# Second expert product of layer 0: from split passes, feature-major, to plain fp32, token-major

## The edit

The second product of layer 0 is computed with the middle as the kept operand and the weights moving, so the output is tokens x 128 features. Both operands stay plain fp32 and the matmuls run in four column tiles of 32 (`columns`). VectorE multiplies the result by the gate, now a scalar per token, and adds it to `acc` in one instruction per tile. The splits of the middle and of the second weights, the spread gates and the final turn are gone. The first weights have three slots instead of two, all raw weights have a place of their own, the middles five slots instead of four. SCORE and the table of filler matmuls (WARM) are new.

```diff
-PROB_SLOTS, STACK_SLOTS = 4, 2
+PROB_SLOTS, STACK_SLOTS = 5, 2
-WEIGHT_SLOTS, RAW_PIECES = 2, 2
+WEIGHT_SLOTS = 3
+OUT_HALVES = 2
 WARM = {
-    ('max', 0, 1, 0, 0, 0): 2, ('max', 0, 1, 1, 3, 0): 2, ('max', 0, 1, 1, 3, 1): 1, ('max', 0, 1, 2, 0, 0): 2,
-    ('expert_half', 0, 0, 6): 2, ('expert_half', 0, 0, 7): 2, ('moe_turn', 0, 1): 1, ('turn', 0, 'y'): 12,
-    ('project', 0, 2, 1): 2, ('max', 0, 2, 1, 1, 0): 1, ('scores', 0, 2, 0, 0, 0): 2, ('out_project', 0, 2): 2
+    ('max', 0, 2, 0, 1, 0): 7, ('max', 0, 1, 1, 2, 1): 5, ('expert_out', 0, 1, 0, 0): 1, ('turn', 0, 'y'): 17,
+    ('max', 0, 0, 3, 1, 0): 2, ('max', 0, 1, 2, 0, 0): 2
 }
...
-        "X": [("expert_split", 0, e, k) for e in range(EXPERTS) for k in range(2)],
-        "O": [step for e in range(EXPERTS) for step in (("expert_half", 0, 0, e), ("expert_out", 0, 0, e, 0))],
+        "O": [("expert_out", b, 0, e, k) for b in range(batch) for e in range(EXPERTS) for k in range(OUT_HALVES)],
...
# VectorE
-                elif kind == "expert_split":
...
-                    eng.tensor_copy(middle_parts[:, 0, some, :], middle[:, some, :]).then_inc(vector_done.sem, 1)
...
                 elif kind == "expert_out" and step[2] == 0:
-                    e = step[3]
+                    e, k = step[3:]
                     eng.wait_ge(values_done.sem, order.done[step])
...
+                    tiles = range(TILES // OUT_HALVES * k, TILES // OUT_HALVES * (k + 1))
+                    for n, t in enumerate(tiles):
+                        after_writer(ACC_TILES[t])
+                        eng.scalar_tensor_tensor(out=acc[:, t, :], in0=one_bank(step)[:, n * P:(n + 1) * P],
+                                                 scalar=gate_of[0][:, t, e:e + 1], in1=acc[:, t, :],
+                                                 op0=ALU.mult, op1=ALU.add).then_inc(vector_done.sem, 1)
...
# TensorE
-                        eng.matmul(dst[:, 1, :], gate_row[:, e, :], gateT_of[0][:, :], start=True, stop=True).then_inc(gates_spread.sem, 1)
...
-                    for f in (2 * half, 2 * half + 1):
-                        ins = split_product(dst[:, 0, :], w_parts[:, e % WEIGHT_SLOTS, 1, :, f, :], middle_parts[:, :, f, :], f == 0, f == 3)
...
+                elif kind == "expert_out" and step[2] == 0:
+                    e, k = step[3:]
+                    eng.wait_ge(outs_loaded[e // (EXPERTS // EXPERT_PIECES)].sem, 16)
+                    eng.wait_ge(probs_ready.sem, order.pair["expert_in", b, 0, e, 1] + 1)
+                    dst = bank(step)
+                    middle = probs[:, order.slot["expert_in", b, 0, e]]
+                    for n, t in enumerate(range(TILES // OUT_HALVES * k, TILES // OUT_HALVES * (k + 1))):
+                        for f in range(QH):
+                            ins = columns(dst[:, n * P:(n + 1) * P], middle[:, f, t * P:(t + 1) * P], expert_w_out[:, e, f, :],
+                                          start=f == n == 0, stop=(n, f) == (TILES // OUT_HALVES - 1, QH - 1))
+                    ins.then_inc(values_done.sem, 1)
```

More of the change, by code:

```diff
@@ L42 @@
 BANKS = 7
-PROB_SLOTS, STACK_SLOTS = 4, 2
+ACC_TILES = tuple(f"acc{t}" for t in range(TILES))
+PROB_SLOTS, STACK_SLOTS = 5, 2
 OWN_TILES = TILES // 2
@@ L115, in chains @@
     ffn = [("stats", 0, "a"), ("norm", 0, "a"), ("turn", 0, "a"), ("route", 0, 0), ("gate_exp", 0, 0),
[L116 removed]
+           ("gate", 0, 0), ("route_turn", 0, 0), ("stats", 0, "y"), ("norm", 0, "y"),
            ("turn", 0, "y"), ("project", 0, 2, 1), ("project", 0, 2, 0), ("second", 0, 2, 1),
@@ L146 @@
 SCORE = """
[L147 to L151, removed]
+AAAAA1CCBLA5A2M2AM5ABKKKAKNCAM2M4A3M4M2A6BA0M2T5M0M2AAM5M2D1M5S0S2M5M0S2AM4T6S0M2M4NVCKM2S0VM4WKM2S4M0S4T6M2M0VM4M2S
+0D6S4M2M0VS4T6VM4S2M0VS4S2S0M5VM2VM5S0M2VS4M0T6S2M4S0VS2M0S4LH6S2VS0S2S4VS0VM4T3VM0S3M5VM0S2VM4S0M2LH6WS0VS4S1VS4T3M
+0LH2WS5FVFS0S2VS5VS0S2F6S4VF1VS5M3FE5FE3E0E5O4F3O6VM3WO1M4S2O0VM0M4WE2E0E4E2O0WT1VS3O2VHWS4S0O3S4S0VO2S0VVS4E2HHE0VV
+HE3E5WO1O5E2O6HE2HO5O0R1E4E2H1O5O6O2FFF4F6G0LF2GGD0I3KM3FM1M5KFI3FM0I5KM2YI0T6M4M2M4S0J3J2S4M0VT6M2VS5M0M2S5M0VS4M2J
+6VVT4S0M2J6S4S0M2VS5VVS0T2S3H2S0VVS4S0G2VVS2G6S4VJ0VVGJ1VJ2H3J6H4
 """
@@ L215, in __init__ @@
         singles = {"turn", "project", "max_turn", "out_project", "route", "route_turn",
-                   "route_bias", "heads_spread", "moe_turn"}
+                   "route_bias", "heads_spread"}
         self.work, self.pair = {}, {}
@@ L241, in __init__ @@
                 self.work[step] = len(self.work)
-            if kind == "expert_out" and step[2] == 0:
-                self.banks[step] = self.banks["expert_half", *step[1:4]]
-            elif kind in ("scores", "expert_in", "max", "expert_half"):
+            if kind in ("scores", "expert_in", "max"):
                 self.banks[step] = [first_bank[step], first_bank[step] + 1]
@@ L263, in __init__ @@
                     free_slots.append((self.slot["scores", *step[1:]], step))
-                elif step[2] == 1 and step[4] == QH - 1:
+                elif step[4] == (OUT_HALVES, QH)[step[2]] - 1:
                     free_slots.append((self.slot["expert_in", *step[1:4]], step))
-            if kind == "expert_split" and step[3] == 1:
-                free_slots.append((self.slot["expert_in", 0, 0, step[2]], step))
             if kind == "scores" and CAUSAL[step[2]] and step[5] == len(score_pairs(*step[2:5:2])) - 1:
@@ L288, in __init__ @@
                 self.act["plain_keys"] = n_act
-            if kind in ("second", "gate_exp", "clear_v", "weight_split", "expert_half") or \
+            if kind in ("second", "gate_exp", "clear_v", "weight_split") or \
                     kind == "project" and step[3] < 2 and step[1:3] in CAST_BY_SCALAR and step != FIRST_QUERIES or \
@@ L294, in __init__ @@
                 self.act[step] = n_act
-            if kind in ("bias", "parts", "own", "stats", "weight_split", "expert_split"):
-                n_pool += {"stats": 2 if step[-1] == "x" else 1, "weight_split": 1 if step[-1] in SHARED_SPLITS else 2, "expert_split": 1, "bias": TILES, "parts": 2, "own": 3}[kind]
+            if kind in ("bias", "parts", "own", "stats", "weight_split"):
+                n_pool += {"stats": 2 if step[-1] == "x" else 1, "weight_split": 1, "bias": TILES, "parts": 2, "own": 3}[kind]
                 self.pool[step] = n_pool
@@ L315, in build @@
         own_half = sb("own_half", [P, 2])
-        raw_weights = sb("raw_weights", [P, RAW_PIECES, EXPERTS // EXPERT_PIECES, 2, 4, P])
-        w_parts = sb("w_parts", [P, WEIGHT_SLOTS, 2, 2, 4, P], F32R)
-        middle_parts = sb("middle_parts", [P, 2, 4, TILES * P], F32R)
+        raw_in = sb("raw_in", [P, EXPERTS, QH, P])
+        expert_w_out = sb("expert_w_out", [P, EXPERTS, QH, P])
+        w_parts = sb("w_parts", [P, WEIGHT_SLOTS, 2, QH, P], F32R)
         a_parts = sb("a_parts", [P, 2, TILES * P], F32R)
-        gate_row = sb("gate_row", [GATE_ROWS, EXPERTS, P], BF16)
         win = sb("win", [P, EXPERTS, P])
@@ L403, in build @@
         loaded = ctx.enter_context(nc.semaphore("loaded"))
-        experts_loaded = [signal(f"experts_loaded{n}", 16) for n in range(EXPERT_PIECES + 1)]
+        experts_loaded = [signal(f"experts_loaded{n}", 16) for n in range(EXPERT_PIECES)]
+        outs_loaded = [signal(f"outs_loaded{n}", 16) for n in range(EXPERT_PIECES)]
+        last_loaded = signal("last_loaded", 16)
         made = signal("made")
@@ L467, in fill_piece @@
                     landed[slot].count()
-        def middle_of(e):
-            return probs[:, order.slot["expert_in", 0, 0, e]]
         def reader_done(eng, reader):
[L476 to L480, removed]
+            eng.wait_ge(values_done.sem, order.done[reader])
         def slot_free(eng, b, u):
@@ L519, in _ @@
                     if what == "y":
-                        order.dve["acc_final"] = written["acc"]
-                    after_writer({"x": "x", "a": "a_sum", "y": "acc"}[what])
+                        order.dve["acc_final"] = max(written[name] for name in ACC_TILES)
+                    after_writer(*{"x": ("x",), "a": ("a_sum",), "y": ACC_TILES}[what])
                     if what == "y":
@@ L561, in _ @@
                            .then_inc(vector_done.sem, 1)
-                        order.dve["residual", b] = written["acc"] = vector_done.count()
+                        order.dve["residual", b] = vector_done.count()
+                        written.update((name, vector_done.n) for name in ACC_TILES)
                 elif kind == "turn":
@@ L713, in _ @@
                     u = step[2]
-                    dst, target = ((acc, "acc"), (a_sum, "a_sum"), (own_acc, "own_acc"))[u]
+                    dst, targets = ((acc, ACC_TILES), (a_sum, ("a_sum",)), (own_acc, ("own_acc",)))[u]
                     if u == 1:
@@ L718, in _ @@
                         eng.wait_ge(gpsimd_done.sem, order.pool["own", b])
-                    after_writer(target)
+                    after_writer(*targets)
```

(108 more changed lines are left out.)

6 lines of the change are left out of this document (removed).

## The program it belongs to

```python
# layer 0, its second branch (D = 128, 512 tokens, E = 8 experts, F = 512)
a      = o @ Wo + bo + x                       # after attention
h2     = _ln(a, ln2_g, ln2_b)
logits = h2 @ Wr + br
topv   = jax.lax.top_k(logits, TOP_K)[0]
w      = softmax(where(logits >= topv[..., -1:], logits, -inf))
mid    = gelu(einsum('bsd,edf->bsef', h2, e_w1) + e_b1, approximate=False)
eo     = einsum('bsef,efd->bsed', mid, e_w2) + e_b2      # the second product
moe    = einsum('bse,bsed->bsd', w, eo)                  # weighted by the gates
return moe + a
# both layers: x = x + attention(layernorm(x)) + ffn(layernorm(x))
```

## Baseline

| | before |
|---|---|
| time, median of 3 (lowest to highest) | 215.36 us (214.98 to 216.05) |
| profiled execution, span of the slowest core | 212.3 us (cores: 207.9 to 212.3) |
| TensorE matmuls busy | 180.5 us (85%) x1892 |
| VectorE busy | 164.5 us (77%) x278 |
| ScalarE busy | 125.0 us (59%) x165 |
| GpSimd busy | 107.5 us (51%) x177 |

### Its profile

One profiled execution on the slowest core, in us unless ns is written; L12 is line 12 of the kernel. 1 busy time (PEld: TensorE's weight loads), 2 busy tenths in 40 slices (PEclk: granted clock), 3 DMA queues, 4 the chain that ended last, 5 costly groups with the idle time before them and its releaser, 6 DMA issues. The chain is left out here.

```text
span 212.3 us, 4836 instructions; the slowest of 8 cores (207.9 to 212.3 us)
## 1 busy us (share of the span) xinstructions
PE 180.5 (85%) x1892; PEld 91.1 (43%) x1892; DVE 164.5 (77%) x278; ACT 125.0 (59%) x165; POOL 107.5 (51%) x177
## 2 busy tenths in 40 slices
PE   7495988759999898898999999897996858889992
PEld 2133434325333333564576446565562513333351
DVE  2579599958899996987788537869766799998545
ACT  5946156434678886688389798463500643656950
POOL 5639577226346754447887798746526111111100
PEclk9978599967999999999999999999999999999998
DMA  3739208950007060000016700020000241000000
GB/s 79 179 90 235 36 2 232 203 132 0 9 0 201 14 199 10 0 0 3 0 28 179 217 15 0 28 77 0 2 2 0 66 129 35 6 11 6 9 3 25
DMA packets 12231, 13.07 MB, mean 62 GB/s; under 512 B 3496, under 2 KB 9440, under 8 KB 12144
## 3 DMA queue, kind: packets, MB, share of 16 engines
q1 hardware_dynamic: 11056, 11.84, 21.9%
q10 hardware_dynamic: 1152, 0.92, 1.8%
HBM read 6.93 MB, written 0.16 MB: 33 GB/s over the span
## 5 line engine op out<-in xcount | busy, mean ns | idle before, releaser
L984 ACT ACTIVATE probs<-psum 128x1024 f32<-128x1024 f32 (+1 forms) x64 | 55.9, 919 | 27.0 <-PE psum L1186 25.0
L668 DVE TENSOR_REDUCE neg_max<-psum 128x2 f32<-128x1024 f32 (+2 forms) x64 | 66.3, 1083 | 4.5 <-PE psum L1160 4.3
L1395 POOL TENSOR_TENSOR middle_parts<-probs,middle_parts 128x512 fp32r<-128x512 f32 x16 | 28.5, 1784 | 14.2 <-DVE middle_parts L860 14.2
L1207 PE MATMUL psum<-probs,v_ones 128*32 128x256 f32 (+3 forms) x384 | 32.9, 432 | 1.1 <-POOL probs L1433 0.8
L1035 ACT ACTIVATE probs<-psum,col 128x512 f32<-128x512 f32 (+1 forms) x40 | 23.4, 643 | 13.6 <-PE psum L1065 6.8
L1433 POOL TENSOR_SCALAR_AFFINE_SELECT probs<-probs 128x512 f32<-128x512 f32 x32 | 21.2, 672 | 14.3 <-ACT probs L984 14.3
L1186 PE MATMUL psum<-q_stack,k_stack 64*128 64x256 bf16 (+3 forms) x192 | 22.1, 297 | 4.9 <-DMA q_stack<-maxT 2.9
L860 DVE CAST middle_parts<-probs 128x1024 fp32r<-128x1024 f32 x16 | 15.8, 988 | 9.1 <-ACT probs L1035 7.3
L1156 PE MATMUL psum<-k_stack,q_stack 64*128 64x512 bf16 (+3 forms) x136 | 20.4, 331 | 2.8 <-DVE neg_max L668 1.1
L1387 POOL TENSOR_TENSOR w_parts<-raw_weights,w_parts 128x512 fp32r<-128x512 f32 x14 | 18.1, 1311 | 6.3 <-ACT w_parts L1008 6.3
L1070 PE MATMUL psum<-middle_parts,w_parts 128*128 128x512 f32 x32 | 13.8, 431 | 3.9 <-POOL middle_parts L1395 2.8
(11 more groups left out here) (183 smaller groups left out, 311.8 us busy)
## 6 DMA issues: line engine op xcount, KB each, us to landing
raw_weights<-w_expert_in SPq DMA_DIRECT2D x4, 512.0 KB, 4.6
raw_weights<-w_expert_out SPq DMA_DIRECT2D x4, 512.0 KB, 6.5
k_stack<-part SPq DMA_DIRECT2D x14, 128.0 KB, 3.8
q_stack<-part SPq DMA_DIRECT2D x10, 128.0 KB, 4.2
projs<-proj SPq DMA_DIRECT2D x1, 512.0 KB
q_stack<-k_stack SPq DMA_DIRECT2D x4, 128.0 KB, 5.9
k_stack<-part ACTq DMA_DIRECT2D x4, 128.0 KB, 3.3
win<-w_in SPq DMA_DIRECT2D x1, 512.0 KB, 4.7
```

Of the source, the lines that this page charges most:

```text
L668: eng.tensor_reduce(neg_max[:, q % 2, :, xs[0]:xs[-1] + 1, i], src, AX_X, ALU.max, negate=True).then_inc(vector_done.sem, 1)
L984: eng.activation(dst, src, ACT.Exp, scale=SCALE).then_inc(probs_ready.sem, 1)
L1207: ins = eng.matmul(sum_bank[COLUMN * c:COLUMN * c + V_COLS, q0:q1], v_ones[u][:, j, g // 2 * QH + c, col0:col0 + V_COLS], probs[:, order.s ...
L1395: eng.tensor_tensor(middle_parts[:, 1, 2 * k, :], middle_of(e)[:, 2 * k, :], middle_parts[:, 0, 2 * k, :].bitcast(F32), ALU.subtract)\
```

## Expected

The prediction took TensorE to set the pace from roughly 88 to 157 us. Gains of 2 (exchange), 3.1 (gates), 3 (waits), 1 (transposes and end) and 1 (order), about 10 us, gave 205.5 us, range 199.5 to 212.

## Timing with the edit

Faster: a run takes 3.6% less time than it did.

The changed kernel takes 207.72 us (median of 4 runs, 207.59 to 208.42), the kernel before 215.25 us in the same comparison: a ratio of 0.9643 with a 95% interval of 0.961 to 0.9675, 3.6% faster. The profiled execution took 208.42 us; its slowest core spans 206.7 us.

What follows compares the result with a forecast made beforehand.

Steps and rivals of the forecast that it cites:

- the exchange on TensorE: Layer 0's second product: three split matmuls, 39.0 us, replaced by 128 groups of column matmuls, 37 us, a gain of 2.
- the waits: TensorE's idle time ahead of the second product, 3.9 us, mostly for GpSimd's part of the split, should nearly vanish: 3.
- TensorE sets the pace: Roughly 88 to 157 us: TensorE busy 59.5 of 64 us; work taken from other engines worth only TensorE's waits and room for attention steps.
- gates and end: In the experts' stage and at its end: gate spreading goes away, 3.1 us; eight transposes and shorter end chain, 1 together.
- order and fillers: Where the change acts: a new order that uses the freed engines gains 1 us.
- the rival of the prediction: New order leaves TensorE gaps, its clock falls; 128 groups take 54 us, 15 more, kernel near 225 us; slower 0.06.

## Looking back

### Why the prediction was right in its time, and wrong in its largest step

The forecast was 205.5 us, within 199.5 to 212, and 207.72 us were measured; the direction and the range hold, the account behind them only in part.

In what follows the stage of the experts runs from the statistics of `a` to those of `y`, the front is what lies ahead of it, and fillers are matmuls of zeros that the kernel puts into TensorE's stream.

**Main cause, as measured.** Two things made the gain. First, in the kernel before TensorE waited for the splits of the middle, and the change removes them. With only the two subtractions of the splits cut to 8 columns, and TensorE's matmuls left as they were, the old kernel fell from 214.78 to 211.0 us (ratio 0.9775, 0.967 to 0.988), and the stage of the experts from 78.0 to 73.5 us on a core at full clock. The change gets rid of this wait, and of the gates' spreading, but pays for it on TensorE: the new product with the old order and the old fillers took 212.34 us (0.9876, 0.980 to 0.9953), 1.2 per cent less where the whole change gives 3.6. Second, the order and the fillers that came with it bring the rest: with the new fillers alone 210.27 us (0.9761, 0.971 to 0.981), with the new order alone 209.43 (0.9725, 0.966 to 0.979), and with both 207.72 (0.9643, 0.961 to 0.968). The order's share is clear of these intervals, if narrowly with the old fillers; the fillers' share is not.

**The step that failed: the exchange on TensorE.** The prediction set 39.0 us of old matmuls against 37 of new ones, a gain of 2, by adding up the lengths of records, and for its lower bound of 35 it took the length of one record, 0.276 us, for a group of eight. But records overlap. Inside a block the old matmuls start 0.23 us apart though each record is 0.39 long, so 96 of them need 22 us, and 24.7 with the ends of their blocks. The 128 new groups occupied 28.9, or 0.226 each. Both terms were too long, the old one by more, so the exchange costs TensorE 4 us or more where a gain of 2 was forecast. The Trainium skill says in "Perfetto Trace Analysis", section "Identifying the Most-Contended Engine", that the busy share of matmuls is not a good measure of how close TensorE is to its limit, since matmuls are pipelined. The trace agrees in this, that the length of a record is no price for a matmul, with 39.0 us by the sum against 24.7 occupied; but where the Trainium skill there has pipelined matmuls look smaller in a trace, the records here are longer than the distance of their starts. The Trainium skill counts four passes for true fp32 in "FP8 and Floating Point Precision", section "TensorE Precision Notes"; against the three matmuls of the split that makes a factor of 1.33, an estimate from that count. The trace comes near it with 28.9 against the 22 inside blocks, or 1.31; against all of the 24.7 it is 1.17.

**Held in size: the waits.** They were put at 3 us. With the new product in the old order and with the old fillers TensorE was idle for 3.0 us of the stage on a core at full clock, against 6.2 before: 3.2 less. With the splits made cheap in the old kernel 3.7 went, and the stage was 4.5 us shorter. In the changed kernel 1.7 are left, and the further 1.3 belong to the new order, as told below. But "TensorE sets the pace", read off 59.5 us busy in 64, holds only in part: with TensorE's matmuls unchanged the stage gave these 4.5 us.

**Held: gates and end.** The eight matmuls that spread the gates were put at 3.1 us and occupied 2.8 from start to start; the eight transposes took 0.9 of the 1 given to them and to the shorter end. What lies behind the experts' stage takes 53.1 us in both kernels.

**Undersized: order and fillers.** They were put at 1 us, with no figure to size them by. Against the new product in the old order and with the old fillers they made 2.3 per cent, about 5 us by the ratios and 4.6 by the times (212.34 to 207.72). Of TensorE's work only one max step, 0.4 us, moves from the stage into the front, so the gain is not moved work. A wait is part of it: in the old order a second product stood right behind the first product of its own expert, and TensorE stopped for 1.4 us on every core until ScalarE had ended that expert's GELU; in the new order another expert's product lies between, and no core has this stop. On the mean of the cores the stage went from 75.7 to 73.8 us, the front from 78.8 to 77.5, the end from 53.7 to 53.1. How the fillers help, if they do, is not settled: they were expected to keep the clock up in the front, and in the old order they did not (10.2 us at the lower level against 10.7). Behind the experts, where the new table has 17 fillers at one step instead of 12, the mean time at the lower level was 1.0 us instead of 3.6 in the old order and 1.4 instead of 2.9 in the new, and that part took 53.0 us instead of 53.7, and 53.1 instead of 54.0; yet the kernel before, with the old fillers and 3.0 us at the lower level, took 53.1 there as well. Whether the new order would have helped the old product was not tried.

**Luck.** The exchange came out about 6 us worse than forecast, the order and the fillers about 4 us better. That the time still came within 2.2 us of the forecast is luck to that extent.

**What kept the gain from being larger.** On cores at full clock through the stage it took 72 us, on the slowest core of the profiled execution 77.6. There TensorE stopped for 2.4 us in the middle of a dense block, while 1 MB of weights for layer 1 was on the DMA queues, and behind the stop, from 142.5 to 145.9 us, its matmuls started 0.43 us apart instead of 0.23; the granted clock was 0.75 in 140 to 145 us, a mix of the 2.4 and the 1.2 GHz level. Two other cores stopped for 1.3 us. With that load issued near 78 us instead of 131 us the stop was gone from all cores, but with the old fillers it was gone too, with the load in its place, so the load alone does not make it, and its cause stays open. Nor did the time move: 207.0 us with the early load stayed within the interval, with six of eight cores still at the lower level for 3.4 us or more of the stage. In the changed kernel five cores do, within 81 to 88 us, ahead of the first expert, and the slowest core once more behind its stop. So the rival of the prediction, that the new order leaves gaps and the clock falls, did come in part: the stage took 73.8 us on the mean of the cores against 72 at full clock, a cost of about 2 us together with the stops, and not the 15 that it was given.

**What sets the pace now.** With half of the new product left out the kernel took 198.5 us in one run, 9.2 less; TensorE's busy time in the stage fell by 13.2 us on a core at full clock, and the stage by 8.4 on the mean of the cores. TensorE now sets the pace of the stage for more than half of that step; beyond it, waits for ScalarE, VectorE and a copy take over.

### What to carry to other kernels

Cost a matmul by the distance between starts inside a block, not by the length of its record or by a sum of groups whose records overlap: here 39.0 us by the sum were 24.7. A busy share near 93% does not rule out a chain on another engine that TensorE waits for. A change that takes work from helper engines may pay even where it adds to TensorE, if TensorE waited for them; making only the helper's instruction tiny, with everything else in place, measures that in one run. When a change comes with a new order, run it in the old order too before giving the gain to the arithmetic.

### What the runs showed of the hardware

- A group of four column matmuls in plain fp32 (128 rows contracted, 128 columns moving) occupied 0.23 us in a long run, as long as one fp32r matmul of 128x512; in layer 1, where they run in blocks of two to four groups, the records gave 0.306 us a group.
- Dense blocks of small matmuls can stop without any wait that the profile shows: 2.4 us on one core, with one packet of the instruction queue in the DMA records beside 1.13 MB of weights and other data. With the weights loaded earlier no core showed more than 0.2 us between matmuls, and with the load in its place and another table of fillers no core did in this product either. What makes the stops is not shown.
- One chip's cores differ by what their clock did, and by such stops: in the changed kernel, with the same program and the same work, the stage took 71.9 to 77.6 us, with 0 to 6.8 us of it at the lower clock level, while in the kernel before, with none of it at the lower level, it took 78.0 to 78.3 on every core.
